# A transformer tower's query stage: attended product split in three, roots batched, one weight copy moved

### Which function is being tuned?

```python
h = tok_ref(x)                      # 6 layers: mix, layernorm, relu FFN (256 -> 1024 -> 256), layernorm; 2048 tokens
h = h + attn_ref(_layernorm(h))     # 16 heads of 64, kernel features of 64
h = h + ffn_ref(_layernorm(h))      # shared expert and 7 routed experts, top 2

def softmax_kernel(data, P, is_query):
    dd = jnp.einsum('bhnd,md->bhnm', dn * data, P)
    diag = (jnp.sum(data * data, axis=-1) * 0.5 * dn * dn)[..., None]
    mx = jnp.max(dd, axis=-1, keepdims=True)            # queries
    return ratio * (jnp.exp(dd - diag - mx) + EPS)
qp = softmax_kernel(q, P, is_query=True)
D_inv = 1.0 / jnp.einsum('bhnm,bhm->bhn', qp, k_cumsum)
out = jnp.einsum('bhme,bhnm,bhn->bhne', ctx, qp, D_inv)
return out.transpose(0, 2, 1, 3).reshape(b, n, H * DH) @ Wo + bo
```

### Which lines change?

- `cmat` becomes a high and a low part, `cmh` and `cml`, and so do the transposed features, `qTh` (ScalarE's copy) and `qTl` (VectorE's subtraction). The attended product goes through `split_product`.
- In three units of four ScalarE squares by head with an accumulator output, and VectorE's sum of squares is left out. The exponential comes ahead of the square.
- The layernorm roots of pairs 0 to 4 are taken once, inside pair 6 of the loop, and those of pairs 5 to 7 once, behind the loop. The application of pairs 0 to 4 lies in pairs 6 and 7 of the loop; turning pairs 5 to 7 comes behind the first shared product.
- ScalarE copies the first weights' high part in layers 1 to 5.
- The last layer's third group takes the narrow form of its second product, in banks of its own, and the waits follow.

```diff
@@ TensorE, attended
                 pe.wait_ge(qT_ok, i * 4 + (j + 1))
+                pe.wait_ge(ql_ok, i * 4 + (j + 1))
...
-                    mm = pe.matmul(bank[6 + b][:, 0:D], qT[hf][:, p, :], cmat[:, hf * 4 + p, :],
-                                   start=(hf == 0 and p == 0), stop=(hf == 1 and p == 3))
+                    mm = split_product(bank[6 + b][:, 0:D], ((qTh[hf][:, p, :], qTl[hf][:, p, :]),
+                                                             (cmh[:, hf * 4 + p, :], cml[:, hf * 4 + p, :])),
+                                       hf == 0 and p == 0, hf == 1 and p == 3)
@@ TensorE, group and the shared expert's start
-                if before:
+                if before and ahead1:
                     pe.wait_ge(s2_ok, n * 4 - 2)
...
-                if not ahead1:
-                    pe.wait_ge(s2_ok, n * 4)
+                if not ahead2:
+                    pe.wait_ge(s2_ok, n * 4 if ahead1 else n * 4 - 2)
                     narrow(l, n, 0)
...
-            pe.wait_ge(rT_ok, 7)
+            pe.wait_ge(rT_ok, 5)
             shared_gate(0)
-            turn_r(7)
+            for p in (5, 6, 7):
+                turn_r(p)
@@ ScalarE
+                if u == NG - 1 and not last:
+                    act.wait_ge(w1_in, l * 16 + 32)
+                    act.activation(w1h[...], w1r[...], ACT.Copy).then_inc(w1h_ok, 1)
...
             def q_square(i, j):
                 act.wait_ge(q_done, i * 4 + (j + 1))
-                act.activation(qsq[j % 2][:], bank[2 * (j % 2)][:], ACT.Square, scale=0.25).then_inc(qsq_ok, 1)
+                if j == 0:
+                    act.activation(qsq[0][:], bank[0][:], ACT.Square, scale=0.25).then_inc(qsq_ok, 1)
+                else:
+                    for h1 in range(HH):
+                        hs = slice(h1 * DH, (h1 + 1) * DH)
+                        ins = act.activation(qsq[j % 2][:, hs], bank[2 * (j % 2)][:, hs], ACT.Square, scale=0.25,
+                                             accum_out=qs[j % 2][:, 1, h1:h1 + 1])
+                    ins.then_inc(qsq_ok, 1)
...
+            def pairs_root(n):
+                a, b = ROOTS[n]                      # ROOTS = ((0, 5), (5, 8))
+                act.wait_ge(norm_step, 3 * NG + 3 * b + n)
+                act.activation(lnrs[:, 2 * a:2 * b], lnm4[...], ACT.Sqrt, bias=eps_t[:, 0:1]).then_inc(norm_std, 1)
...
+            def q_pair(i, n=None):
                 for j in range(4):
                     q_turned(i, j - 3)
-                    if j == 3:
-                        pair_root(i)
+                    q_exp(i, j - 1)
+                    if j == 0 and n is not None:
+                        pairs_root(n)
                     q_square(i, j)
-                    q_exp(i, j - 1)
@@ VectorE
+            def turned_low(i, j):
+                dve.wait_ge(qT_ok, i * 4 + (j + 1))
+                dve.tensor_tensor(qTl[...], bank[4 + j % 2][:], qTh[...], ALU.subtract).then_inc(ql_ok, 1)
...
+            for k in range(4):
+                dve.wait_ge(c_ok, k + 1)
+                dve.tensor_tensor(cml[...], bank[cmat_bank[k]][:], cmh[...], ALU.subtract).then_inc(kc2_ok, 1)
...
+                for j in range(4):
+                    exponents(i, j - 1)
+                    turned_low(i, j - 3)
+                    features(i, j - 2)
...
-                    split(w1_in, l + 1, w1r, w1h, w1h_ok, w1l, w1_ok)
+                    low(w1h_ok, l + 2, w1r[:], w1h[:], w1l[:], w1_ok)
```

More of the change, by code:

```diff
@@ L62 @@
 LG = 4
+ROOTS = ((0, 5), (5, 8))
 ZS = 2
@@ L151, in build @@
         wq = sb("wq", [P, KD, HD])
+        qTl = beneath(*((f"qTl{i}", [P, 4, P]) for i in range(2)))
         wpkh = beneath(("wpkh", [P, KD, HD]))
         sb("wpkh_room", [P, KD * HD])
+        cml = beneath(("cml", [P, NP, D]))
         wv = sb("wv", [P, KD, HD])
@@ L243, in build @@
         kcum = sb("kcum", [P, HD])
-        cmat = sb("cmat", [P, NP, D])
+        cmh = sb("cmh", [P, NP, D], F32R)
         qe = [sb(f"qe{i}", [P, HALF]) for i in range(2)]
@@ L247, in build @@
         qp = [sb(f"qp{i}", [P, HALF]) for i in range(2)]
-        qT = [sb(f"qT{i}", [P, 4, P]) for i in range(2)]
+        qTh = [sb(f"qTh{i}", [P, 4, P], F32R) for i in range(2)]
         qs = [sb(f"qs{i}", [P, 2, HH]) for i in range(2)]
@@ L347, in build @@
         ke_ok, kh_ok, kacc_ok, kp_ok, ctx_done = sem("ke_ok"), sem("kh_ok"), sem("kacc_ok"), sem("kp_ok"), sem("ctx_done")
-        tta_ok, ttd_ok = sem("tta_ok"), sem("ttd_ok")
+        tta_ok, ttd_ok, ql_ok = sem("tta_ok"), sem("ttd_ok"), sem("ql_ok")
         ct_done, ct_ok, kc_done, kc_ok = sem("ct_done"), sem("ct_ok"), sem("kc_done"), sem("kc_ok")
@@ L356, in build @@
         io_ok, rt_done, rT_ok, l_done = sem("io_ok"), sem("rt_done"), sem("rT_ok"), sem("l_done")
-        rt_step, pe_exp, slots_ok = sem("rt_step"), sem("pe_exp"), sem("slots_ok")
+        rt_step, slots_ok = sem("rt_step"), sem("slots_ok")
         zero_in, scattered, hx_ok = sem("zero_in"), sem("scattered"), sem("hx_ok")
@@ L378, in token_bank @@
         def token_bank(p):
-            return bank[7 if p == 7 else p % 2]
+            return bank[{5: 5, 6: 4, 7: 7}.get(p, p % 2)]
         def normed_bank(i):
@@ L714, in with_features @@
                 if i == 4:
-                    pe.wait_ge(s2_ok, NL * NG * 4 - 2)
+                    pe.wait_ge(s2_ok, NL * NG * 4 - 4)
                 elif i > 5:
@@ L1041, in _ @@
                     pe.wait_ge(c_ok, 4)
+                    pe.wait_ge(kc2_ok, 6)
                 if j == 3:
@@ L1155, in _ @@
             turn_features(last, 3)
-            for p in (4, 5):
-                turn_r(p)
+            turn_r(4)
             attended(last, 3)
-            turn_r(6)
             pe.wait_ge(h2_ok, NT + 1)
@@ L1311, in group @@
                     turned_a(l, u, n, 1)
+                if u == NG - 1 and not last:
+                    act.wait_ge(w1_in, l * 16 + 32)
+                    act.activation(w1h[:].rearrange("p a n -> p (a n)"), w1r[:].rearrange("p a n -> p (a n)"), ACT.Copy)\
+                        .then_inc(w1h_ok, 1)
                 if last and u == 3:
@@ L1425, in _ @@
                 act.wait_ge(c_done, k + 1)
-                act.activation(cmat[:, 2 * k:2 * k + 2, :].rearrange("p a n -> p (a n)"), bank[cmat_bank[k]][:], ACT.Copy)\
+                act.activation(cmh[:, 2 * k:2 * k + 2, :].rearrange("p a n -> p (a n)"), bank[cmat_bank[k]][:], ACT.Copy)\
                     .then_inc(c_ok, 1)
@@ L1431, in q_turned @@
                 act.wait_ge(tq_done, i * 4 + (j + 3))
[L1432 to L1437, removed]
+                act.activation(qTh[j % 2][:].rearrange("p a n -> p (a n)"), bank[4 + j % 2][:], ACT.Copy).then_inc(qT_ok, 1)
+            def pairs_root(n):
+                a, b = ROOTS[n]
+                act.wait_ge(norm_step, 3 * NG + 3 * b + n)
+                act.activation(lnrs[:, 2 * a:2 * b], lnm4[:, 4 * a:4 * b].rearrange("p (t k) -> p t k", k=2)[:, :, 1], ACT.Sqrt,
                                bias=eps_t[:, 0:1]).then_inc(norm_std, 1)
@@ L1442, in _ @@
                     q_turned(0, 0)
+                if j >= 2:
+                    q_exp(0, j - 1)
                 if j > 0:
                     q_square(0, j)
-                if j >= 2:
-                    q_exp(0, j - 1)
-            with act.Fori(1, NT // 2) as i:
+            def q_pair(i, n=None):
                 for j in range(4):
                     q_turned(i, j - 3)
-                    if j == 3:
-                        pair_root(i)
+                    q_exp(i, j - 1)
+                    if j == 0 and n is not None:
+                        pairs_root(n)
                     q_square(i, j)
-                    q_exp(i, j - 1)
+            with act.Fori(1, 6) as i:
+                q_pair(i)
+            q_pair(6, 0)
+            q_pair(7)
             def tokens_turned(p):
@@ L1478, in _ @@
             tokens_turned(4)
-            tokens_turned(5)
-            tokens_turned(6)
             def shared_silu(n):
@@ L1500, in shared_high @@
                 act.activation(hsh[n % 3][r, :], hsr[n % 3][r, :], ACT.Copy).then_inc(hsh_ok, 1)
-            pair_root(last + 1)
+            pairs_root(1)
             x_high(1)
             shared_silu(0)
-            tokens_turned(7)
+            for p in (5, 6, 7):
+                tokens_turned(p)
             shared_silu(1)
@@ L1508, in _ @@
             act.wait_ge(rt_step, 3)
-            act.activation(pr[:], pr[:], ACT.Exp).then_inc(pe_exp, 1)
+            act.activation(pr[:], pr[:], ACT.Exp).then_inc(xh_ok, 1)
             for n in range(2, FIC * NG):
@@ L1663, in norm2 @@
             def norm2(n, g):
-                dve.wait_ge(s2_ok, n * 4 + 4)
+                dve.wait_ge(s2_ok, n * 4 + (2 if isinstance(n, int) and n == NL * NG - 2 else 4))
                 statistics(n, 1, lambda t: s2[:, t, :], ln2_step)
@@ L1700, in group @@
                 if before:
-                    sum2_wide(n - 1, (u - 1) % 2, 1)
+                    if ahead1:
```

(73 more changed lines are left out.)

### What does the profiler show before the change?

The page is one execution under the profiler, slowest core; times in us unless marked ns, Lnnn a source line. Parts: engine busy times, 40 slices in busy tenths (PEclk is TensorE's granted clock), DMA queues, the critical chain, the costliest instruction groups (busy, mean ns, idle before and its releaser), DMA issues.

```text
span 1380.9 us, 24284 instructions
## 1 busy us (share of the span) xinstructions
PE 1346.6 (98%) x7645; PEld 1184.5 (86%) x7646; DVE 1086.4 (79%) x2164; ACT 764.4 (55%) x1435; POOL 316.9 (23%) x386
## 2 busy tenths in 40 slices
PE   7999999999999999999999999999999999999996
PEld 6888888888888888888888778888888899999996
DVE  5788988978988988888888886877755378777884
ACT  4765776676667666765532665776742333333332
POOL 6000100110010001003168303334405312222222
PEclk9999999999999999999999999999999999999998
DMA  8513212222221312200122422000072677778883
GB/s 237 185 48 119 102 49 79 100 88 78 93 84 58 124 48 87 101 28 28 47 92 108 144 70 88 26 28 23 17 318 101 247 257 248 247 247 249 249 249 97
DMA packets 46404, 168.69 MB, mean 122 GB/s; under 512 B 7024, under 2 KB 26608, under 8 KB 37776
## 3 DMA queue, kind: packets, MB, share of 16 engines
q1 hardware_dynamic: 30048, 116.75, 23.3%
q0 software_dynamic: 16304, 51.28, 13.3%
HBM read 118.96 MB, written 41.17 MB: 116 GB/s over the span
## 4 chain that ended last, share of the span: by engine, by line
PE 88%; DVE 6%; ACT 3%; issue 2%; DMA 1%; POOL 0%; POOLq 0%; ACTq 0%; DVEq 0%
PE pair L808 11%; PE pair L755 10%; PE pair L757 10%; PE pair L756 10%; PE quad L755 7%; PE quad L757 7%; PE quad L756 7%; PE pair L809 5%; PE pair L999 4%; PE quad L790 2%; PE pair L964 2%; PE quad L1119 2%; PE quad L749 1%; PE quad L727 1%; PE quad L792 1%
## 5 line engine op out<-in xcount | busy, mean ns | idle before, releaser
L808 PE MATMUL pair<-w2p,hTh 128*128 128x512 f32 x736 | 263.0, 400 | 0.0
L809 PE MATMUL pair<-w2p,hTl 128*128 128x256 f32 x736 | 205.4, 279 | 0.0
L1671 DVE TENSOR_TENSOR hTl<-hTr,hTh 128x512 fp32r<-128x512 f32 x192 | 127.4, 685 | 52.9 <-ACT hTh L1227 52.9
L808 PEld LDWEIGHTS pair<-w2p,hTh 128*128 128x128 f32 x736 | 138.2, 188 | 30.7
L755 PE MATMUL pair<-aTh,w1h 128*128 128x512 f32 x384 | 150.5, 392 | 4.9 <-DVE w1l L1671 2.9
L757 PE MATMUL pair<-aTh,w1l 128*128 128x512 f32 x384 | 149.7, 390 | 0.0
L756 PE MATMUL pair<-aTl,w1h 128*128 128x512 f32 x384 | 149.4, 389 | 0.0
L1224 ACT ACTIVATE hTr<-pair,colv 128x512 f32<-128x512 f32 x192 | 131.9, 687 | 27.1 <-PE pair L757 25.6
L809 PEld LDWEIGHTS pair<-w2p,hTl 128*128 128x128 f32 x736 | 138.8, 189 | 0.0
L564 POOL DMA_DIRECT2D wg_hi<-ph x22 | 11.9, 542 | 518.7 <-DVE pl L1671 518.7
L1227 ACT ACTIVATE hTh<-hTr 128x512 fp32r<-128x512 f32 x192 | 121.4, 632 | 6.1
(11 more groups left out here) (343 smaller groups left out, 3699.0 us busy)
## 6 DMA issues: line engine op xcount, KB each, us to landing
lo<-wg_lo SPq DMA_DIRECT2D x38, 1408.0 KB, 5.7
px<-in_wgu POOLq DMA_DIRECT2D x22, 448.0 KB, 4.8
wg_hi<-ph POOLq DMA_DIRECT2D x22, 448.0 KB, 2.8
wg_lo<-pl POOLq DMA_DIRECT2D x22, 448.0 KB, 4.2
wgh<-wg_hi SPq DMA_DIRECT2D x7, 1408.0 KB, 14.6
w1r<-in_w1T SPq DMA_DIRECT2D x6, 1024.0 KB, 4.9
w2r<-in_w2T SPq DMA_DIRECT2D x6, 1024.0 KB, 4.9
slots_x<-zero POOLq DMA_DIRECT2D x40, 130.0 KB, 4.8
```

Of the source, the lines that this page charges most:

```text
L808: pe.matmul(pair[half][:, k, :], hTh[:, c, ts], w2p[:, :, c, :], start=(c == 0), stop=False, skip_group_check=True)
L809: mm = pe.matmul(pair[half][:, k, D:2 * D], hTl[:, c, ts], w2h[:, c, :], start=False, stop=(c == FC - 1), skip_group_check=True)
L1671: dve.tensor_tensor(part, whole, high_part, ALU.subtract).then_inc(ok, 1)
```

### How fast was the old version?

| what | us |
| --- | --- |
| median of three runs (lowest, highest) | 1383.97 (1380.59, 1385.1) |
| the profiled execution's own time | 1382.47 |
| its span in the profile | 1380.9 |
| PE, DVE, ACT, POOL busy over the span | 1346.6, 1086.4, 764.4, 316.9 |
| query stage, first to last attended product | 846.1 to 997.9 |
| PE, DVE, ACT busy in 878 to 898 | 20.00, 15.49, 14.32 |
| mean ACT square, DVE sum of squares, DVE product qp (each 128x512) | 0.595, 0.675, 0.692 |
| PE waiting for `w1l` in the layers, 4 times | 2.9 |
| PE waiting for VectorE's `s` before the last group's widening, once | 1.3 |
| one w1 copy by VectorE; by ScalarE, in the first layer | 1.22; 1.91 |
| ACT idle before `an` at a layer's end (571.84) | 3.31 |

### What happened to the run time?

Change in run time: -0.48%.

The changed kernel takes 1375.41 us (1373.67 to 1376.35, 12 runs) against 1382.08 us (1377.96 to 1385.1, 12 runs) for the kernel before on the same chips. The ratio is 0.9952, with a 95% interval of 0.9943 to 0.9962. The profiled execution took 1374.51 us, its span is 1373.0 us. The median fell by 6.7 us, the spans differ by 7.9. Executions of one kernel differ by some 3 us with the mean granted clock: of 16 of the kernel before, the seven at 0.996 or 0.997 took 1378.15 to 1379.45 us, the nine at 0.992 to 0.994 took 1381.04 to 1383.04.

The account below looks back on a forecast made before the run. The query stage was taken to run at TensorE's pace, with ScalarE doubtful. Gains of 11 (attended product), 3 (copies) and 1 (dropped wait) made 15 us, less 5 for ScalarE's unevenness: 1374 us, range 1365 to 1384.

Parts of the forecast that it names:

- the layers: Layers: ScalarE's weight copies were to save 3 us and a wait dropped in the last layer 1 us.
- the query stage: Queries, 843 to 998 us: at TensorE's pace, busy throughout; 11 us to be saved if no other engine becomes the limit.
- the attended product: Query stage: twelve float32r products take 1.38 us in place of 1.74; 0.36 us less per unit, 11 us over 32 units.
- a discount of 5: Query stage: 5 us taken off the expected gain because ScalarE is uneven, heavy in three units of four.
- the copies: Layers: ScalarE's 1.9 us weight copy fits its 3.3 us wait; TensorE's four 0.7 us waits go, 3 us.
- the dropped wait: Last layer: a 1.3 us wait goes, entered as 1 us in the sum.
- bound by TensorE: Query stage, 843 to 998 us: runs at TensorE's pace, busy throughout at full clock.
- the only doubtful one: ScalarE in the query loop: 14.9 us against 18.5 in four units, before 24 unpriced accumulator readings.
- the added subtraction on VectorE: Query loop: 0.69 us more per unit, a 0.68 us sum dropped in three of four; 3.9 becomes about 4.05 us.
- The late roots and applications of three pairs: Behind the queries: they come late together while the first shared product comes earlier; about even.
- a guess of 0.10 us for each of 24: ScalarE's accumulator readings in four units: at 0.10 us each it just fits, at 0.15 levels with TensorE, at 0.21 no gain.
- 4.05 us of 4.6: VectorE in one query unit: busy time rises from 3.9 to about 4.05 us of the 4.6 left.

### Why was the prediction right, and where it was not?

The forecast was 1374 us, and 1375.41 us was measured (ratio 0.9952, 0.9943 to 0.9962, against the kernel before). The direction was right and the time near, but not for the reasons given. The forecast took 10 us off 1383.97; the kernel before had a median of 1382.08 us in its 12 runs, and 6.7 us came off that. Of the 10 us, 4 were for the layers, which gave 5, and 6 for the query stage (11 for the attended product, less a discount of 5), which gave 1.5.

**The main cause of the measured gain is the layers.** The kernel before with only the ScalarE copy of the first weights and the last layer's narrow group ran 4.8 us faster (ratio 0.9969, 0.9956 to 0.9982). Between executions of like granted clock the difference is 5.0 us. The forecast gave this part 4 us: 3 for the copies (four waits of TensorE for the low part of the weights, 0.72 us each) and 1.3 for the dropped wait. The mechanism was right, the size of the copies small: from the first widening of layer 0 to that of layer 5 TensorE's lead grew by 4.4 us, 0.9 at each of five boundaries, and by 1.3 us in the last group. There are five such waits in the kernel before, one of them put down to "issue", and each is 0.16 us longer than listed, as the row ahead of it lasts longer than its product holds the engine. The timeline of the kernel before at the fifth: the widening starts 0.99 us behind the product ahead of it, where 0.12 is the pace.

```profile
572.84 0.28 PE L792 MATMUL quad<-mixp,xTl 128*128 128x256 f32 x1
573.83 0.47 PE L755 MATMUL pair<-aTh,w1h 128*128 128x512 f32 x1 [0.72 <-issue]
```

In the timeline of the changed kernel ScalarE copies while VectorE is still elsewhere, VectorE's subtraction starts at 566.07, and the widening at 568.83, without a wait:

```profile
563.44 1.93 ACT L1319 ACTIVATE w1h<-w1r 128x2048 fp32r<-128x2048 f32 x1
...
566.07 2.28 DVE L1693 TENSOR_TENSOR w1l<-w1r,w1h 128x2048 fp32r<-128x2048 f32 x1
...
568.83 0.40 PE L758 MATMUL pair<-aTh,w1h 128*128 128x512 f32 x1
```

**The 11 us for the attended product did not come.** That is the step that failed: the forecast took the query stage for bound by TensorE, saw ScalarE as the only doubtful one, and counted the added subtraction on VectorE as load, not by the moment at which it falls. TensorE's own share was right: twelve products at 0.12 us, a unit (one tile, half the heads) of 4.60 us in place of 4.92 once nothing holds it. Twenty-nine of the 32 units at 4.60 us would be 133.4 us, 10.7 less than the 144.15 of before. They took 141.57, and the whole query stage, from the first features turned to the first shared product, shrank only from 159.0 to 157.5 us. With the attended product put back to plain float32 and all else as changed, the kernel took 1374.64 us (ratio 0.9955, 0.9939 to 0.9970): the split earned nothing as the kernel stood. Once GpSimd is kept off VectorE by one wait (1370.85 us, below), it beats the plain product by 3.8 us by the medians, still not 11. Where its gain went:

- 4.5 us to GpSimd. The new subtraction of 0.69 us moves VectorE's product `qp` back to the moment at which GpSimd starts its own product `qe*kcum`. Where GpSimd is first, by 0.07 us, `qp` takes 1.75 to 1.77 us in place of 0.69, ten times in 32 (an eleventh, beside two smaller instructions of GpSimd, takes 0.92); where VectorE is first, by 0.2 us, GpSimd takes 1.64 us in place of 1.28. With the plain product, and so without the subtraction, `qp` took 0.69 us in all 32. With GpSimd made to start behind `qp` by one wait the kernel took 1370.85 us (ratio 0.9927, 0.9914 to 0.9941), `qp` 0.69 us in all 32, and the 29 units 137.12 us in place of 141.57.
- 2.2 us to the batching, and in part perhaps to GpSimd again. The application of five pairs (`hx`) stands in the last eight units of the loop. With GpSimd made to start behind `qp`, the last four still took 5.30, 5.38, 5.07 and 4.84 us in place of 4.60, together 2.2 us over. GpSimd's product falls beside the application there: three times the second of two `hx` takes 1.38 us in place of 0.41, 2.9 us in all (in the changed kernel it is 1.37 us, twice). In the kernel before, where no product of GpSimd ran beside them, every `hx` took 0.41 us. How much of the 2.2 us is this hold and how much the applications' own 0.41 us each was not separated. The timeline of the kernel with GpSimd behind `qp`, then of the kernel before:

```profile
957.70 0.69 DVE L1985 SCALAR_TENSOR_TENSOR qp<-qe,qr 128x512 f32<-128x512 f32 x1
958.31 1.70 DVE L2023 TENSOR_SCALAR hx<-hres,lnm,lnrs 128x256 f32<-128x256 f32 x2
958.47 1.39 POOL L636 TENSOR_TENSOR rows_mem<-qe,kcum 128x512 f32<-128x512 f32 x1 [2.97 <-DVE qp L1985]
```

```profile
887.77 0.74 DVE L1985 TENSOR_SCALAR hx<-hres,lnm,lnrs  x2 [0.27 <-DVE lnrs L1980]
```

- 1.5 us at the entry, where the first unit took 6.05 us in place of 4.60. With these three some 2.6 of the 10.7 us are left.
- 1.0 us behind the loop, which took 15.9 us to the first shared product in place of 14.85. The late roots and applications of three pairs, which the forecast called about even, did not cost this: with the plain product the same stretch took 13.2 us. The split did, as each of the last products now also waits for its `qTl` (3.2 us in three waits from the stage's entry to its end).

The Trainium skill says this of the collision, on its page "SBUF — State Buffer", section "Who interferes with whom": a VectorE instruction with two SBUF inputs contends with a GpSimd instruction that reads SBUF, and the order of issue decides who blocks. The trace agrees: `qp` reads `qe` and `qr` from SBUF and took 1.77 us behind GpSimd's product, while `qTl`, which reads one operand from PSUM, stayed at 0.69 us beside GpSimd's `wshl` product. The application `hx`, which reads one tensor and two columns, was held as well, as told above.

**ScalarE was suspected and was not the limit.** The forecast had it at 14.9 us in four units before the readings of the accumulator, with a guess of 0.10 us for each of 24, 17.3 in all, and took off 5 us for its unevenness. The readings cost 0.09 to 0.10 us each, as guessed, but the squares cost less than the exponentials they were priced by: 0.10 us from square to reading, where an exponential by head takes 0.20. So it is busy for 14.1 to 15.2 us in all. With its work unchanged and only GpSimd made to start behind `qp`, most units took 4.60 us, TensorE's own pace, with ScalarE busy for 14.4 of 18.4 us. With the sums back on VectorE, and ScalarE freed, the kernel was not faster but 1.4 us slower (1376.85 us, ratio 0.9979, 0.9968 to 0.9990). That the 5 us of discount covered half of what VectorE and GpSimd cost was luck.

**VectorE was counted, not timed.** It was given 4.05 us of 4.6 and let go. The load was even a little less: with `qp` never held it is busy for 15.2 us in four units, 3.8 in one. With the sums of all squares back on it most units still took 4.6 to 5.0 us. What was missed is at which moment each product falls and who else reads SBUF then.

### What carries over to other kernels?

When work moves onto an engine that has room, also look at what moves later on it, and put its products beside GpSimd's in the timeline. A hold of 1.1 us shows as a longer busy time and not as a wait, and one wait that orders the two won 3.5 us here by the ratios and 4.6 by the medians. Look then at what the moved product meets in its new place. Batching a root saves table loads, but the applications that it gathers need a place as well. Price a change with several parts part by part: here the weight copy and the last group gave 4.8 of 6.7 us, and the split of the attended product, as it stood, nothing. And compare the distance between starts, not only the list of waits: both here, in the layers and in the queries, the list was short of what could be won.

### What did the runs show of the hardware?

An ACTIVATE (one ScalarE instruction) by head had one of two paces. The timeline of ScalarE in the changed kernel: eight exponentials with a column of biases take 1.57 us to the next start, just under 0.2 each; a square without one is followed by its accumulator reading after 0.10 to 0.11 us, and the next square comes 0.09 us later. So eight squares with eight readings take as long as eight exponentials. The two differ in their function too, and which of the differences sets the pace was not tried here.

```profile
896.73 1.75 ACT L1405 ACTIVATE qe<-quad,qm 128x64 f32<-128x64 f32 x8
898.30 0.28 ACT L1415 ACTIVATE qsq<-quad 128x64 f32<-128x64 f32 x1
898.41 0.27 ACT L1415 ACTIVATION_READ_ACCUMULATOR qsq<-quad 128x1 f32 x1
898.50 0.29 ACT L1415 ACTIVATE qsq<-quad 128x64 f32<-128x64 f32 x1
```

The Trainium skill, page "ScalarE: Activation LUTs", section "What ACT_TABLE_LOAD costs", says that each [128,1] pointer operand adds about 93 ns. The trace agrees: 0.20 against 0.105 us.

The granted clock fell for some microseconds near the end of the query stage, at 980 to 1010 us, in the profiles of all kernels but one, the kernel before with the layers' part alone. TensorE had been idle for parts of that stretch in all of them: for 1.2 us from 980 to 995 before, and for 1.8 us from 980 to 1000 with the layers' part alone, where the clock did not fall. In the ten microseconds from 1000 us the granted clock was 0.66 before, 0.83 after, and 1.00 with the layers' part alone:

```profile
1000.00:1010.00 10.00, 9.51 (x46) 8.15 (x46) 3.67 (x6) 4.42 (x6) 0.16 (x1) 0.66 0.94 391
```

```profile
1000.00:1010.00 10.00, 10.00 (x52) 8.60 (x53) 3.04 (x6) 3.99 (x5) 0.00 (x0) 0.83 1.01 430
```

```profile
1000.00:1010.00 10.00, 10.00 (x65) 8.98 (x65) 3.54 (x8) 4.72 (x7) 0.00 (x0) 1.00 1.01 427
```

A share such as 0.66 is a mean of the two levels, 2.4 and 1.2 GHz. In the kernel before twelve products of 512 columns ran at 0.43 us each there in place of 0.23, 2.4 us. What decides between falling and not was not tried.
